# Attention on one core: one of sixteen row maxima of a pair goes by a ScalarE copy, GpSimd folds and a short VectorE maximum

**Profile.** The page is one execution under the profiler, slowest core; times in us unless marked ns, Lnnn a source line. Parts: engine busy times, 40 slices in busy tenths (PEclk is TensorE's granted clock), DMA queues, the critical chain, the costliest instruction groups (busy, mean ns, idle before and its releaser), DMA issues. The chain is left out here.

```text
span 1630.6 us, 25431 instructions
## 1 busy us (share of the span) xinstructions
PE 1321.3 (81%) x8424; PEld 633.8 (39%) x8429; DVE 1093.0 (67%) x2022; ACT 839.3 (51%) x1770; POOL 275.3 (17%) x460
## 2 busy tenths in 40 slices
PE   5999746899999999999999976999945658566665
PEld 2667524122222222222222244677734454334535
DVE  6444376899999999999999644444456555215753
ACT  5222135288888888888888835332216122111612
POOL 0714442121012002200000000702451000000000
PEclk9999968599999999999999997999986879658678
DMA  7111122011111111222221009301120000000001
GB/s 231 51 29 52 55 55 30 10 23 25 25 25 25 24 25 25 26 26 26 26 26 18 5 4 267 95 3 33 52 78 7 5 4 7 0 0 2 1 11 53
DMA packets 50910, 60.53 MB, mean 37 GB/s; under 512 B 10928, under 2 KB 39312, under 8 KB 49520
## 3 DMA queue, kind: packets, MB, share of 16 engines
q1 hardware_dynamic: 46400, 50.09, 14.7%
q0 software_dynamic: 4352, 8.99, 1.7%
q10 hardware_dynamic: 48, 0.04, 0.0%
HBM read 32.01 MB, written 16.40 MB: 30 GB/s over the span
## 5 line engine op out<-in xcount | busy, mean ns | idle before, releaser
L1393 DVE TENSOR_REDUCE at_negm<-at_ps_s 128x1 f32<-128x1024 f32 x512 | 605.7, 1220 | 29.0 <-PE at_ps_s L1475 22.0
L1458 ACT ACTIVATE at_pT<-at_ps_p 128x512 f32<-128x512 f32 x1024 | 537.9, 602 | 94.4 <-PE at_ps_p L1488 90.3
L1475 PE MATMUL at_ps_s<-a_KT,a_QT 48*128 48x512 bf16 x1024 | 345.1, 396 | 5.7 <-DVE at_negm L1393 3.0
L1488 PE MATMUL at_ps_p<-a_QT,a_KT 50*128 50x512 bf16 x1024 | 319.5, 385 | 30.9 <-ACT at_pT L1458 24.9
L1509 PE MATMUL at_ps_o<-at_pT,a_vx 128*9 128x512 f32 x2048 | 268.4, 596 | 5.6 <-ACT at_oT L1446 5.6
L1488 PEld LDWEIGHTS at_ps_p<-a_QT,a_KT 50*128 50x128 bf16 x1024 | 76.9, 94 | 356.8 <-ACT at_pT L1458 326.7
L1475 PEld LDWEIGHTS at_ps_s<-a_KT,a_QT 48*128 48x128 bf16 x1024 | 75.2, 94 | 89.0 <-DVE at_negm L1393 70.7
L1362 POOL TENSOR_TENSOR at_mp<-at_negm,g_zero 128x16 bf16<-128x16 f32 x32 | 6.9, 215 | 583.4 <-DVE at_negm L1393 433.8
L2392 DVE RECIPROCAL sc_sq<-sc_sq 128x128 f32<-128x128 f32 (+11 forms) x27 | 20.3, 751 | 74.6 <-ACT sc_sq L2362 74.6
L1509 PEld LDWEIGHTS at_ps_o<-at_pT,a_vx 128*9 128x9 f32 x2048 | 31.4, 88 | 64.9 <-issue 55.6
L919 DVE TENSOR_TENSOR fax_gu<-fax_ps_b,fax_sg 128x352 f32<-128x352 f32 x36 | 18.9, 524 | 50.7 <-ACT fax_sg L895 50.7
(11 more groups left out here) (463 smaller groups left out, 2195.1 us busy)
## 6 DMA issues: line engine op xcount, KB each, us to landing
g_xwgu<-xwgu SPq DMA_DIRECT2D x4, 1536.0 KB
Hs<-fill SPq DMA_DIRECT2D x2, 2600.0 KB, 10.6
a_QT<-a_parts SPq DMA_DIRECT2D x64, 48.0 KB
a_KT<-a_parts SPq DMA_DIRECT2D x64, 48.0 KB
g_xwd<-xwd SPq DMA_DIRECT2D x4, 768.0 KB
g_w<-w SPq DMA_DIRECT2D x2, 1232.0 KB, 14.5
fa_hs<-Hs SPq DMA_DIRECT2D x18, 130.0 KB, 2.1
fb_hs<-Hs SPq DMA_DIRECT2D x18, 130.0 KB, 2.1
```

Of the source, the lines that this page charges most:

```text
L1393: nc.vector.tensor_reduce(out=negm[:, u, at:at + 1], in_=ps_s[:, h, :], axis=AX.X, op=ALU.max, negate=True).then_inc(s_mx, 1)
L1458: nc.scalar.activation(pT[:, (PT_ * i + s) % 3 * 4 + n, :], ps_p[:, k % SLOTS, :], ACT.Exp, scale=SCALE).then_inc(s_e, 1)
L1475: mm = nc.tensor.matmul(ps_s[:, h, half * CW:(half + 1) * CW], QT[r, i % RING, t * P:(t + 1) * P], KT[r, i % RING, half * CW:(half + 1) * ...
L1488: nc.tensor.matmul(ps_p[:, k % SLOTS, :], KT[r, i % RING, s * P:(s + 1) * P], QT[r, i % RING, half * CW:(half + 1) * CW], start=True, stop ...
```

**Starting point.**

| | us |
|---|---|
| median of 3 runs | 1641.63 |
| lowest and highest | 1636.22, 1642.6 |
| the profiled execution's own time | 1632.34 |
| span of its trace | 1630.6 |
| VectorE busy, TensorE busy, ScalarE busy, GpSimd busy (whole span) | 1093.0, 1321.3, 839.3, 275.3 |
| the row maxima (L1393): first and last start | 286.7, 919.8 |

**Task.**

```python
def _L0_attn_ref(x, Wq, Wk, Wv, Wo, qn_w, kn_w):
    B, N, D = x.shape            # 4, 1024, 128
    H = NUM_HEADS                # 16
    Dh = D // H                  # 8
    scale = Dh ** (-0.5)
    q = rms_norm(proj(Wq), qn_w)
    k = rms_norm(proj(Wk), kn_w)
    v = proj(Wv)
    scores = jnp.einsum('bhnd,bhmd->bhnm', q, k) * scale
    attn = jax.nn.softmax(scores, axis=-1)
    out = jnp.einsum('bhnm,bhmd->bhnd', attn, v)
    out = out.transpose(0, 2, 1, 3).reshape(B, N, D)
    return out @ Wo.T
...
x = x + _L0_attn_ref(_layernorm(x, axis=-1), ...)
```

**Modification.** In each pair the second head's first row maximum (t = 0, h = 1) no longer goes by VectorE's reduction from `ps_s`. ScalarE copies those scores (128 x 1024) into one of two buffers in SBUF: for pairs 0 and 1 ahead of the loop, for pair i + 2 behind the first exponential of step 6 of pair i (`ASIDE_S` is 8 + 0 - 3 + 1 = 6). GpSimd folds the copy from 1024 columns to 128 in three rounds, each of a subtraction, a maximum with zero and an addition, nine instructions in turn. VectorE reduces the 128 columns left behind the pair's fifteen direct reductions. The semaphore counts are set accordingly: the query products of the next tile of that head wait for the copy, and the split of the maxima waits for the short maximum as well.

```diff
@@ -1265,6 +1265,28 @@
     return 0 if i == 0 else 1 + PAIR_TURNS * (i - 1) + 4 * MAX_AT
 
 
+ASIDE_T = 0
+REST = 128
+FOLDS = 9
+ASIDE_S = PT_ + ASIDE_T - LEAD + 1
+
+
+def aside(i, t, h):
+
+    return h == 1 and t == ASIDE_T
+
+
+def asides(i, t, h):
+
+    return sum(1 for j in range(i + 1) for v in range(PT_) for g in range(2)
+               if aside(j, v, g) and (j, v, g) <= (i, t, h))
+
+
+def directs(i, t, h):
+
+    return 2 * PT_ * i + 2 * t + h + 1 - asides(i, t, h)
+
+
 def stage_attention(nc, sems, K, A):
 
     identb = K["identb"]
@@ -1279,6 +1301,7 @@
         oT = m.sb("oT", [P, 2, CW])
         r1 = m.sb("r1", [P, 256])
         on = m.sb("on", [P, 2, CW])
+        scores = (on.rearrange("p u n -> p (u n)"), m.sb("sc", [P, N])[:, :])
         stats = Stats(m, K)
         ps_s = m.ps("ps_s", [P, 2, N])
         ps_p = m.ps("ps_p", [P, SLOTS, CW])
@@ -1290,6 +1313,9 @@
         s_z = m.sem("s_z")
         s_s = m.sem("s_s")
         s_mx = m.sem("s_mx")
+        s_cp = m.sem("s_cp")
+        s_fd = m.sem("s_fd")
+        s_pm = m.sem("s_pm")
         s_sp = m.sem("s_sp")
         s_p = m.sem("s_p")
         s_e = m.sem("s_e")
@@ -1352,9 +1378,30 @@
 
         @block.gpsimd
         def _(pool):
+            def folded(i, folds):
+                for t in range(PT_):
+                    if aside(i, t, 1):
+                        n = asides(i, t, 1)
+                        pool.wait_ge(s_cp, n)
+                        w = N // 2
+                        while w >= REST:
+                            x = scores[(n - 1) % 2]
+                            lo, hi = x[:, 0:w], x[:, w:2 * w]
+                            nc.gpsimd.tensor_tensor(out=lo, in0=lo, in1=hi, op=ALU.subtract).then_inc(s_fd, 1)
+                            pool.wait_ge(s_fd, folds + 1)
+                            nc.gpsimd.tensor_scalar(out=lo, in0=lo, scalar1=0.0, scalar2=None,
+                                                    op0=ALU.max).then_inc(s_fd, 1)
+                            pool.wait_ge(s_fd, folds + 2)
+                            nc.gpsimd.tensor_tensor(out=lo, in0=lo, in1=hi, op=ALU.add).then_inc(s_fd, 1)
+                            folds += 3
+                            pool.wait_ge(s_fd, folds)
+                            w //= 2
+                return folds
+
             def split_max(i):
                 u = i % 2
-                pool.wait_ge(s_mx, 16 * (i + 1))
+                pool.wait_ge(s_mx, directs(i, PT_ - 1, 1))
+                pool.wait_ge(s_pm, asides(i, PT_ - 1, 1))
                 if i >= 2:
                     pool.wait_ge(s_p, turn_max(i - 2) + 1)
                 x = negm[:, u].rearrange("p (h t) -> p h t", h=2)
@@ -1363,6 +1410,7 @@
                 pool.wait_ge(s_sp, 2 * i + 1)
                 nc.gpsimd.tensor_tensor(out=o[:, :, 1, :], in0=x, in1=o[:, :, 0, :], op=ALU.subtract).then_inc(s_sp, 1)
 
+            folds = folded(0, 0)
             split_max(0)
             n = 0
             for i in range(PAIRS):
@@ -1377,6 +1425,7 @@
                         pool_parts(nc, pool, K, A, r1, s_st, n, unit % 2, b + 1, unit // 2 * 256, 256)
                         n += 1
                 if i + 1 < PAIRS:
+                    folds = folded(i + 1, folds)
                     split_max(i + 1)
 
         @block.vector
@@ -1388,10 +1437,18 @@
                     dve.wait_ge(s_sp, 2 * (i - 1))
                 for t in range(PT_):
                     for h in range(2):
+                        if aside(i, t, h):
+                            continue
                         dve.wait_ge(s_s, 16 * i + 2 * t + h + 1)
                         at = h * PT_ + t
                         nc.vector.tensor_reduce(out=negm[:, u, at:at + 1], in_=ps_s[:, h, :], axis=AX.X, op=ALU.max,
                                                 negate=True).then_inc(s_mx, 1)
+                for t in range(PT_):
+                    if aside(i, t, 1):
+                        n, at = asides(i, t, 1), PT_ + t
+                        dve.wait_ge(s_fd, FOLDS * n)
+                        nc.vector.tensor_reduce(out=negm[:, u, at:at + 1], in_=scores[(n - 1) % 2][:, 0:REST],
+                                                axis=AX.X, op=ALU.max, negate=True).then_inc(s_pm, 1)
 
             def scaled(c):
                 dve.wait_ge(s_r, c + 1)
@@ -1445,6 +1502,15 @@
                     act.wait_ge(s_oc[u], 128 * (i // 2))
                 nc.scalar.activation(oT[:, u, :], ps_o[:, :], ACT.Copy).then_inc(s_oe, 1)
 
+            def set_aside(i, t):
+                n = asides(i, t, 1)
+                act.wait_ge(s_s, 16 * i + 2 * t + 2)
+                if n > 2:
+                    act.wait_ge(s_pm, n - 2)
+                nc.scalar.activation(scores[(n - 1) % 2], ps_s[:, 1, :], ACT.Copy).then_inc(s_cp, 1)
+
+            set_aside(0, ASIDE_T)
+            set_aside(1, ASIDE_T)
             evac_max(0)
             for i in range(PAIRS):
                 for s in range(PT_):
@@ -1459,6 +1525,8 @@
                                              scale=SCALE).then_inc(s_e, 1)
                         if s == 1 and n == 2 and i:
                             evac_out(i - 1)
+                        if s == ASIDE_S and n == 0 and i + 2 < PAIRS:
+                            set_aside(i + 2, ASIDE_T)
             evac_out(PAIRS - 1)
             act.wait_ge(s_oe, PAIRS)
             send(act, PAIRS - 1, 1)
@@ -1468,9 +1536,12 @@
             def by_query(i, t, h, half):
                 if t == 0 and h == 0 and half == 0 and i >= RING - 1:
                     pe.wait_ge(s_ld[i % RING], loads(i))
-                n = 16 * i + 2 * t + h
-                if half == 0 and n >= 2:
-                    pe.wait_ge(s_mx, n - 1)
+                if half == 0 and i + t:
+                    j, v = (i, t - 1) if t else (i - 1, PT_ - 1)
+                    if aside(j, v, h):
+                        pe.wait_ge(s_cp, asides(j, v, h))
+                    else:
+                        pe.wait_ge(s_mx, directs(j, v, h))
                 r = slice(h * HR, h * HR + KR)
                 mm = nc.tensor.matmul(ps_s[:, h, half * CW:(half + 1) * CW], QT[r, i % RING, t * P:(t + 1) * P],
                                       KT[r, i % RING, half * CW:(half + 1) * CW], start=True, stop=True)
@@ -1514,7 +1585,8 @@
                 b, u = c // 2, c % 2
                 if j == 0:
                     if c == 0:
-                        pe.wait_ge(s_mx, 16 * PAIRS)
+                        pe.wait_ge(s_mx, directs(PAIRS - 1, PT_ - 1, 1))
+                        pe.wait_ge(s_pm, asides(PAIRS - 1, PT_ - 1, 1))
                     pe.wait_ge(s_rs, b + 1)
                     if c >= 2:
                         pe.wait_ge(s_on, c - 1)
```

**Estimate beforehand.** The prediction took the loop of exponentials, slots and value products to bound the kernel, at 19.7 us a pair. Uncovered copies in thirty pairs add 11 us, the start gives back about 1, giving 1652 us, range 1632 to 1668.

**Effect.** The kernel needs nearly the same time, 0.33% more.

| | before | after |
|---|---|---|
| median, us (20 runs each) | 1637.41 | 1642.35 |
| ratio to the kernel before, 95% interval | | 1.0033 (1.0022 to 1.0045) |
| span of the profiled execution, us | 1630.6 | 1645.9 |
| first to last start of an exponential in it, us | 643.0 (315.1 to 958.1) | 648.0 (317.4 to 965.4) |

The kernel became slower by 0.33%, 5.4 us by the ratio (3.6 to 7.4). The two spans differ by 15.3 us, but only 5.0 us of that lie in the attention. The rest lies outside that stretch, almost all of it in stages that the change doesn't touch: what is left of the span without the stretch runs from 987.6 to 997.9 us over the five profiles of this study. So the attention is read from the traces, pair by pair, and the whole from the ratios.

The account below looks back on a forecast made before the run.

Parts of the forecast that it names:

- VectorE sets no pace: In the attention's steady pairs: VectorE's wall adds nothing to 19.7 us; the about 1.0 us taken from it becomes idle time.
- The size of the uncovered copy: Step 6 on ScalarE: copy about 1.0 us, 0.64 hidden by idle time, 0.36 us a pair delaying the next exponential.
- The start gives back 1 us: At the attention's start, where VectorE sets the pace alone: its relief was to give back about 1 us.
- Folds and short maximum hold up nothing: GpSimd's folds have most of a pair's time; the short maximum, a few tenths late, is covered by the transpose's slack.

**Why the prediction had the direction right and the size wrong.**

**Main cause.** The change made the kernel 0.33% slower (1.0022 to 1.0045) because its ScalarE copy of 1024 columns doesn't quite fit into the idle time of the step in which it stands. The copy keeps ScalarE from the next exponential for 0.90 us, the step has 0.74 us free, and 0.16 us a pair remain; the pair went from 19.74 to 19.90 us, and 30 pairs make 4.9 us. With the copy alone, VectorE's work unchanged, the pair grew by 0.19 us, where that copy, from SBUF, holds ScalarE for 0.94 us; in that run no other engine waited for the copy within the loop, so TensorE's wait for it in the changed kernel (0.17 us a pair) isn't the cause. With the copy moved to a step that had 0.31 us of idle time and not 0.64, it grew by 0.50.

**VectorE sets no pace: right.** The prediction read the pace from the loop in which four exponentials (2.07 us) and an idle 0.31 us make a step of 2.38 us, although VectorE was busy for 96% of the attention's steady part. With one of VectorE's sixteen reductions left out, and nothing put in its place, 29 pairs took 572.45 us against 572.41. The engine with the highest busy share was not the one to relieve; it idles where the loop lets it, before the query products.

**The size of the uncovered copy: wrong, and the step that failed.** The prediction set the copy's length, about 1.0 us, against the 0.64 us that the timeline shows as idle, and got 0.36 us a pair, 11 us in all. The copy's length was right: 1.02 us. But an instruction's length is not what it takes from its engine. In this trace an exponential of 512 columns lasts 0.60 us and the next one starts 0.49 us after it; the last 0.11 us overlap. That counts twice here. The copy holds the engine for 0.90 us and not 1.02, and the idle 0.64 us begins at the end of an exponential whose last 0.11 us could have been overlapped, so 0.74 us were free (from the start of that exponential to the next start it is 1.23 us, less 0.49). What remains is 0.16 us, less than half of 0.36. Four exponentials in 2.07 us with 0.60 for one, both in the profile before, already give the 0.49.

The Trainium skill has the same difference ("Perfetto Trace Analysis", section Optimizing Scalar/DVE Operations): a ScalarE instruction carries an access overhead of about 51 ns on PSUM and 93 ns on SBUF in engine time, and about twice that in its profiled latency, since the half for the write acknowledgement overlaps with the next instruction. With the 0.833 ns a column of "ScalarE: Activation LUTs" (section What ACT_TABLE_LOAD costs) that is an estimate of 0.90 us for the copy from PSUM and 0.95 from SBUF; the traces have 0.90 and 0.94. The overlap itself differs: it is 0.12 us from PSUM and 0.11 from SBUF here, where by the page's halves it would be 0.05 and 0.09, and the measurement decides.

**The starting point and the range.** The prediction added its 10 us to 1641.63, the median of three runs; twenty runs of the same kernel have 1637.41. Of the 9.65 us by which its 1652 missed the measured 1642.35, 4.22 come from that and 5.43 from the size of the change. The range, 1632 to 1668, holds the time of the kernel before as well, so that the measured time lies in it says nothing for the mechanism. And 0.33% lies within half a per cent, to which the prediction gave 0.27, less than the 0.55 for slower.

**The start gives back 1 us: wrong.** From the first reduction to the copy of the first pair's maxima it took 24.84 us before and 24.96 after. The prediction had expected the start to be shorter, as VectorE alone sets the pace there. In the timeline of the kernel after, VectorE waits as soon as it has one product less to reduce:

```profile
289.01 1.23 DVE L1444 TENSOR_REDUCE at_negm<-at_ps_s 128x1 f32<-128x1024 f32 x1 [0.42 <-PE at_ps_s L1546]
291.36 2.36 DVE L1444 TENSOR_REDUCE at_negm<-at_ps_s 128x1 f32<-128x1024 f32 x2 [1.13 <-PE at_ps_s L1546]
```

The next product has to go into the buffer that the first reduction had just released, so the 1.2 us of the reduction that is gone return as a wait of 1.13 us. Two heads with one buffer each let VectorE gain nothing there.

**Folds and short maximum hold up nothing: right, the second narrowly.** The prediction left GpSimd most of a pair's time for the folds and let the transpose's slack cover the late short maximum. One pair's folds in GpSimd's timeline, and what follows them:

```profile
593.52 1.26 POOL L1390 TENSOR_TENSOR at_sc<-at_sc 128x512 f32<-128x512 f32 x1 [2.69 <-ACT at_sc L1510]
594.88 1.48 POOL L1392 TENSOR_SCALAR at_sc<-at_sc 128x512 f32<-128x512 f32 x1
...
601.49 0.45 POOL L1395 TENSOR_TENSOR at_sc<-at_sc 128x128 f32<-128x128 f32 x1
610.23 0.21 POOL L1409 TENSOR_TENSOR at_mp<-at_negm,g_zero 128x16 bf16<-128x16 f32 x1 [8.28 <-DVE at_negm L1450]
```

The nine folds take 8.4 us, and GpSimd then waits 8.28 us for VectorE's short maximum, which comes at 609.72 behind the pair's direct ones. The split of the maxima ended 0.42 us ahead of their transpose before and 0.07 us after; the transpose itself stands 1.51 us behind the start of the value products in both.

**What to carry to other kernels.**

An instruction put into an engine's idle time costs the spacing of starts less the spacing that was free, not its length less the printed idle time: take the spacing from a row of several instructions in turn (four in 2.07 us, one in 0.60). It is the price where nothing else of the loop is held up by the instruction: the two steps around the output's copy on ScalarE (0.48 us from start to start, 0.41 free) take 5.00 us in the kernel before, 0.25 more than two others and not 0.07, and there the next value products wait 0.19 us for the copy. Before relieving an engine that is 96% busy, add up the other loop of waits: where six ordinary steps and two longer ones already give the measured pair, the relief turns into idle time. Work moved into a loop that has no slack over a whole round is paid in each round, so it belongs in the step with the largest gap: here 0.16 us a pair in one step and 0.50 in the next.

**What the runs showed of the hardware that was not expected.**

- The same copy of 128 x 1024 f32 on ScalarE holds the engine for 0.90 us from PSUM and 0.94 from SBUF, and lasts 1.02 and 1.05 us.
- On GpSimd the maximum of a tile with a constant is dearer than the sum or difference of two tiles: 1.48 us against 1.26 for 128 x 512 f32.
- Nine GpSimd folds a pair in SBUF left VectorE's reductions from PSUM at 1220 ns.
